# Six stacked part products in place of nine, and score and maximum products on opposite halves of the partitions

**Profiler page.** One profiled execution on the slowest core, in us unless ns is written; L12 is line 12 of the kernel. 1 busy time (PEld: TensorE's weight loads), 2 busy tenths in 40 slices (PEclk: granted clock), 3 DMA queues, 4 the chain that ended last, 5 costly groups with the idle time before them and its releaser, 6 DMA issues.

```text
span 1430.1 us, 28127 instructions
## 1 busy us (share of the span) xinstructions
PE 1383.3 (97%) x8192; PEld 665.9 (47%) x8192; DVE 1179.5 (82%) x2890; ACT 780.1 (55%) x1028; POOL 159.9 (11%) x459
## 2 busy tenths in 40 slices
PE   4999999999699999999999999999999999999998
PEld 2666666666233332333323332332322467767776
DVE  7878877777988888888888888888888587777775
ACT  3433333333177777777777777777777633323332
POOL 3011111111211111111111111111111000000000
PEclk9999999999799999999999999999999999999999
DMA  6000000000101111111111111111112210111000
GB/s 192 1 23 12 13 23 23 23 23 23 56 32 49 48 50 56 50 48 47 47 47 47 48 50 52 53 49 47 47 47 66 57 34 25 33 33 32 24 8 16
DMA packets 47014, 59.18 MB, mean 41 GB/s; under 512 B 8928, under 2 KB 25184, under 8 KB 46944
## 3 DMA queue, kind: packets, MB, share of 16 engines
q1 hardware_dynamic: 46944, 58.35, 12.9%
HBM read 32.51 MB, written 25.43 MB: 41 GB/s over the span
## 4 chain that ended last, share of the span: by engine, by line
PE 89%; DVE 6%; issue 2%; DMA 1%; SPq 0%; ACT 0%; DVEq 0%; ACTq 0%
PE ps L763 20%; PE ps L903 17%; PE ps L866 17%; PE ps L887 15%; PE ps L750 14%; PE ps L720 2%; DVE mx L1234 1%; DVE X L1088 1%; PE ps L740 1%; PE ps L684 1%; PE ps L876 1%; DVE act L1076 1%; PE ps L727 0%; PE ps L757 0%; DMA o_parts<-ot 0%
## 5 line engine op out<-in xcount | busy, mean ns | idle before, releaser
L1234 DVE TENSOR_REDUCE mx<-ps 128x1 f32<-128x512 f32 x1024 | 640.2, 684 | 83.5 <-PE ps L866 78.1
L657 ACT ACTIVATE probs<-ps 128x1024 f32<-128x1024 f32 x512 | 501.6, 1019 | 189.8 <-PE ps L887 189.6
L866 PE MATMUL ps<-K,Q 96*128 96x512 bf16 x1008 | 389.0, 387 | 4.0 <-DVE mx L1234 4.0
L887 PE MATMUL ps<-Q,K 99*128 99x512 bf16 x1024 | 387.3, 381 | 0.3 <-ACT probs L657 0.3
L588 ACT ACTIVATE sg<-ps,unscale 128x512 f32<-128x512 f32 x256 | 173.8, 687 | 309.7 <-PE ps L763 282.1
L903 PE MATMUL ps<-probs,vh 128*32 128x512 f32 x2048 | 272.6, 604 | 0.6 <-ACT probs L657 0.6
L750 PEld LDWEIGHTS ps<-w,act 128*128 128x128 f32 x2048 | 247.9, 192 | 17.1
L866 PEld LDWEIGHTS ps<-K,Q 96*128 96x128 bf16 x1008 | 98.0, 97 | 332.3 <-DVE mx L1234 273.5
L750 PE MATMUL ps<-w,act 128*128 128x128 f32 x2048 | 249.0, 275 | 0.0
L1076 DVE SCALAR_TENSOR_TENSOR act<-ps,unscale,sg 128x512 f32<-128x512 f32 x256 | 183.3, 745 | 58.1 <-PE ps L763 17.9
L763 PE MATMUL ps<-x_hi,w_hi 128*128 128x512 f16 x512 | 194.9, 381 | 11.8 <-DVE act L1076 7.7
(11 more groups left out here) (88 smaller groups left out, 623.0 us busy)
## 6 DMA issues: line engine op xcount, KB each, us to landing
o_parts<-ot SPq DMA_DIRECT2D x64, 256.0 KB, 3.7
Q<-q_stack SPq DMA_DIRECT2D x64, 144.0 KB
K<-k_stack SPq DMA_DIRECT2D x192, 48.0 KB
att<-o_parts SPq DMA_DIRECT2D x16, 256.0 KB, 3.6
q_stack<-parts SPq DMA_DIRECT2D x24, 128.0 KB, 2.3
k_stack<-parts SPq DMA_DIRECT2D x24, 128.0 KB, 2.3
probs<-w_in SPq DMA_DIRECT2D x8, 256.0 KB, 4.7
rden<-rdens SPq DMA_DIRECT2D x8, 256.0 KB, 4.0
```

The costliest lines, as they stand in the source:

```text
L657: nc.scalar.activation(probs[:, kb % PSLOTS, :], score[kb % 2].rearrange("p a b -> p (a b)"), ACT.Exp, scale=SCALE).then_inc(probs_ready, 1)
L866: nc.tensor.matmul(maxps[bank], Q[0:FILLED, u, t * P:(t + 1) * P], K[0:FILLED, u, half * CH:(half + 1) * CH], start=True, stop=True).then_ ...
L887: last = nc.tensor.matmul(score[kb % 2][:, j, :], K[0:ROWS, u, kb * P:(kb + 1) * P], Q[0:ROWS, u, j * CH:(j + 1) * CH], start=True, stop=True)
L1234: nc.vector.tensor_reduce(mx[:, u % 2, i % 2, i // 2:i // 2 + 1], bank, AX_X, ALU.max).then_inc(max_read, 1)
```

**Timings so far.**

| what | value |
|---|---|
| median of three runs | 1433.43 us (1431.8, 1433.43, 1436.04) |
| the profiled execution's own time | one execution like these, with no time of its own beside its span |
| its span | 1430.1 us |
| TensorE busy | 1383.3 us, 97% |
| VectorE busy | 1179.5 us, 82% |
| ScalarE busy | 780.1 us, 55% |
| chain that ended last, TensorE's share | 89% |
| the same chain by line: value products L903, maximum products L866, score products L887 | 17%, 17%, 15% |
| mean granted TensorE clock | 0.993 of full speed |

**Reference program.**

```python
x = x + 0.5 * ffn(layernorm(x))          # x: (4, 1024, 128) float32
x = x + attention(layernorm(x))
x = x + 0.5 * ffn(layernorm(x))

def attention(x):                        # 16 heads of 8 dimensions
    q, k, v = split(x @ qkv_w + qkv_b)
    q, k = rotary(q), rotary(k)
    scores = einsum('bhqd,bhkd->bhqk', q, k) * 8 ** -0.5
    return softmax(scores) @ v @ out_w + out_b

def ffn(x):                              # 8 experts, the 2 best of each token weighted
    val, gate = split(einsum('nc,efc->nef', x, W1))      # 256 + 256
    return sum over experts of weight * (val * silu(gate)) @ W2
```

**Patch.** The stack holds the products of parts (0,0), (0,1), (0,2), (1,0), (1,1), (2,0): 48 rows of 8 dimensions each, and 51 with the maximum. The products (1,2), (2,1) and (2,2) are left out. Each part is stored as often as the stack has it, so that a head's stack is loaded with one transfer for queries and one for keys. The four slots of loaded heads lie two on partitions 0 to 63 and two on partitions 64 to 127, so that heads n and n+2 are on opposite halves. In the order of TensorE the maximum product stands ahead of the value products rather than behind them.

```diff
@@ -47,9 +47,12 @@
 NH = B * H
 KB = T // P
 PARTS = 3
-STACK = PARTS * PARTS * HD
-FILLED = 96
-ROWS = FILLED + PARTS
+K_PARTS = (0, 0, 0, 1, 1, 2)
+Q_PARTS = (0, 1, 2, 0, 1, 0)
+GROUPS = len(K_PARTS)
+STACK = GROUPS * HD
+ROWS = STACK + PARTS
+HALF = 64
 PAIRS = KB // 2
 VW = 32
 PIECE = H * CH // P
@@ -107,8 +110,8 @@
 
 
 def build(nc, x_in, qkv_w, qkv_b, v_b, out_w, out_b, wr_t, w1_in, w2_t, cos_t, sin_t, out):
-    q_stack = nc.dram_tensor("q_stack", (NH, PARTS, HD, T), BF16).ap()
-    k_stack = nc.dram_tensor("k_stack", (NH, PARTS, HD, T), BF16).ap()
+    q_stack = nc.dram_tensor("q_stack", (NH, STACK, T), BF16).ap()
+    k_stack = nc.dram_tensor("k_stack", (NH, STACK, T), BF16).ap()
     rdens = nc.dram_tensor("rdens", (NCH, H, CH), F32).ap()
     o_parts = nc.dram_tensor("o_parts", (NH, P, CH), F32).ap()
     with ExitStack() as ctx:
@@ -173,8 +176,10 @@
         rest = sb("rest", [P, 2, CH])
         parts = sb("parts", [P, 2, PARTS, CH], BF16)
 
-        Q = sb("Q", [P, QSLOTS, T], BF16)
-        K = sb("K", [P, QSLOTS, T], BF16)
+        Q_all = sb("Q", [P, QSLOTS // 2, T], BF16)
+        K_all = sb("K", [P, QSLOTS // 2, T], BF16)
+        Q = [Q_all[u // 2 * HALF:(u // 2 + 1) * HALF, u % 2, :] for u in range(QSLOTS)]
+        K = [K_all[u // 2 * HALF:(u // 2 + 1) * HALF, u % 2, :] for u in range(QSLOTS)]
         probs = sb("probs", [P, PSLOTS, T])
 
         w1_rows = [probs[:, e // 2, e % 2 * 2 * F:(e % 2 + 1) * 2 * F].rearrange("p (k d) -> p k d", k=BLK)
@@ -309,10 +314,10 @@
 
 
             def store_parts(r, u):
-                for w, stack in ((0, q_stack), (1, k_stack)):
+                for w, stack, which in ((0, q_stack, Q_PARTS), (1, k_stack, K_PARTS)):
                     sp.wait_ge(lo_ready, 4 * r + 2 * u + w + 1)
-                    for i in range(PARTS):
-                        dst = stack[bass.ds(r * H, H), i, :, u * CH:(u + 1) * CH]
+                    for g, i in enumerate(which):
+                        dst = stack[bass.ds(r * H, H), g * HD:(g + 1) * HD, u * CH:(u + 1) * CH]
                         sp.dma_start(dst, parts[:, w, i, :]).then_inc(stored[w], 16)
 
 
@@ -323,25 +328,22 @@
                     store_parts(r, u)
             store_parts(NCH // CPB - 1, 0)
             for w in range(2):
-                sp.wait_ge(stored[w], 16 * PARTS * (NCH - 1))
+                sp.wait_ge(stored[w], 16 * GROUPS * (NCH - 1))
 
 
             def load_head(r, u):
                 n = QSLOTS * r + u
 
                 at_least(sp, probs_used, PAIRS * (n - QSLOTS + 1))
-                q_part = q_stack[bass.ds(n, 1)].rearrange("n i d t -> n (i d) t").to_broadcast((PARTS, PARTS * HD, T))
-                sp.dma_start(Q[0:STACK, u, :], q_part).then_inc(head_loaded[u], 16)
-                for j in range(PARTS):
-                    at = j * PARTS * HD
-                    sp.dma_start(K[at:at + PARTS * HD, u, :],
-                                 k_stack[bass.ds(n, 1), j, :, :].to_broadcast((PARTS, HD, T))).then_inc(head_loaded[u], 16)
+                for tile, stack in ((Q, q_stack), (K, k_stack)):
+                    sp.dma_start(tile[u][0:STACK, :],
+                                 stack[bass.ds(n, 1)].rearrange("n s t -> (n s) t")).then_inc(head_loaded[u], 16)
 
 
             def load_mrow(r, u):
                 n = QSLOTS * r + u
                 sp.wait_ge(mrow_ready, n + 1)
-                sp.dma_start(Q[FILLED:ROWS, u, :].rearrange("p (t c) -> p t c", t=KB),
+                sp.dma_start(Q[u][STACK:ROWS, :].rearrange("p (t c) -> p t c", t=KB),
                              mrow[:, u % 2, :]).then_inc(mrow_loaded[u], 16)
 
             def store_o(r, u):
@@ -359,7 +361,7 @@
             store_parts(NCH // CPB - 1, 1)
             load_mrow(0, 0)
             for w in range(2):
-                sp.wait_ge(stored[w], 16 * PARTS * NCH)
+                sp.wait_ge(stored[w], 16 * GROUPS * NCH)
 
             def head(r, u, load=True, rows=True):
 
@@ -452,9 +454,8 @@
             nc.gpsimd.tensor_copy(identb[:], ident[:]).then_inc(consts_ready, 1)
 
             seq.then(nc.gpsimd.memset(vh[:], 1.0))
-            seq.then(nc.gpsimd.memset(Q[64:96, :, :], 0.0))
-            seq.then(nc.gpsimd.memset(K[64:96, :, :], 0.0))
-            nc.gpsimd.memset(K[96:P, :, :], 1.0).then_inc(stacks_ready, 1)
+            seq.then(nc.gpsimd.memset(K_all[32:HALF, :, :], 1.0))
+            nc.gpsimd.memset(K_all[HALF + 32:P, :, :], 1.0).then_inc(stacks_ready, 1)
             pool.wait_ge(stacks_ready, 1)
 
 
@@ -566,7 +567,7 @@
             def hi_part(c, w):
                 sc.wait_ge(rot_sum, 2 * c + w + 1)
 
-                at_least(sc, stored[w], 16 * PARTS * c)
+                at_least(sc, stored[w], 16 * GROUPS * c)
                 nc.scalar.activation(parts[:, w, 0, :], qf[:, w, :], ACT.Copy).then_inc(hi_ready, 1)
 
             def mid_part(c, w):
@@ -830,14 +831,14 @@
 
 
                 at_least(pe, max_read, i - FIRST_BANKS + 1)
-                nc.tensor.matmul(first_maxps[i % FIRST_BANKS], Q[0:FILLED, 0, i // 2 * P:(i // 2 + 1) * P],
-                                 K[0:FILLED, 0, i % 2 * CH:(i % 2 + 1) * CH], start=True, stop=True).then_inc(max_in_psum, 1)
+                nc.tensor.matmul(first_maxps[i % FIRST_BANKS], Q[0][0:STACK, i // 2 * P:(i // 2 + 1) * P],
+                                 K[0][0:STACK, i % 2 * CH:(i % 2 + 1) * CH], start=True, stop=True).then_inc(max_in_psum, 1)
 
 
             pe.wait_ge(silu_done, 2 * E * NCH)
             pe.wait_ge(act_ready, 2 * E * NCH)
             pe.wait_ge(acc_done, E * NCH)
-            pe.wait_ge(head_loaded[0], 16 * (1 + PARTS))
+            pe.wait_ge(head_loaded[0], 32)
             for i in range(HALVES):
                 if i == FIRST_BANKS:
                     x2_transposes(NCH - 1)
@@ -858,13 +859,13 @@
                     before = max(b for b in range(HALVES) if MAX_BANK[b] == bank) - HALVES
                 n = QSLOTS * r + u
                 if i == 0:
-                    pe.wait_ge(head_loaded[u], 16 * (1 + PARTS) * (r + 1))
+                    pe.wait_ge(head_loaded[u], 32 * (r + 1))
 
                 at_least(pe, max_read, HALVES * n + before + 1)
                 if bank == MT_BANK and before < MT_AT <= i:
                     at_least(pe, mrow_ready, n)
-                nc.tensor.matmul(maxps[bank], Q[0:FILLED, u, t * P:(t + 1) * P],
-                                 K[0:FILLED, u, half * CH:(half + 1) * CH], start=True, stop=True).then_inc(max_in_psum, 1)
+                nc.tensor.matmul(maxps[bank], Q[u][0:STACK, t * P:(t + 1) * P],
+                                 K[u][0:STACK, half * CH:(half + 1) * CH], start=True, stop=True).then_inc(max_in_psum, 1)
 
             def max_transpose(r, u, maxes=True):
 
@@ -884,8 +885,8 @@
                 if j == 0:
 
                     at_least(pe, probs_ready, g - 1)
-                last = nc.tensor.matmul(score[kb % 2][:, j, :], K[0:ROWS, u, kb * P:(kb + 1) * P],
-                                        Q[0:ROWS, u, j * CH:(j + 1) * CH], start=True, stop=True)
+                last = nc.tensor.matmul(score[kb % 2][:, j, :], K[u][0:ROWS, kb * P:(kb + 1) * P],
+                                        Q[u][0:ROWS, j * CH:(j + 1) * CH], start=True, stop=True)
                 if j == 1:
                     last.then_inc(scores_in_psum, 1)
 
@@ -919,12 +920,12 @@
                         if 2 * kb + j == MT_AT and row:
                             max_transpose(r + (u + 1) // QSLOTS, (u + 1) % QSLOTS, maxes)
 
+                        if maxes:
+                            max_scores(r + (u + 2) // QSLOTS, (u + 2) % QSLOTS, 2 * kb + j)
                         if j == 1 and kb % 2 and kb >= 3:
                             weigh_values(r, u, kb // 2 - 1)
                         elif j == 1 and kb == 1 and not first:
                             weigh_values(r + (u - 1) // QSLOTS, (u - 1) % QSLOTS, PAIRS - 1)
-                        if maxes:
-                            max_scores(r + (u + 2) // QSLOTS, (u + 2) % QSLOTS, 2 * kb + j)
                     if early == 0 and kb == 2:
 
                         pe.wait_ge(max_read, HALVES * NH)
```

**Predicted.** TensorE limits attention before the change and VectorE after it: at most 82 us can go, less 12 to 25 us of VectorE idle, a gain of about 65 us, to 1368 us, range 1352 to 1403.

**After the run.** New time over old: 0.984, so faster.

| | before | after |
|---|---|---|
| median of the runs | 1432.97 us | 1410.7 us (1408.22 to 1411.14) |
| ratio to before, 95% interval | | 0.984 [0.9826, 0.9854] |
| span of the profiled execution | 1430.1 us | 1408.9 us |
| first hidden product of the first feed-forward layer | 21.8 us | 15.1 us |
| first score product | 389.9 us | 386.6 us |

The kernel is faster by 22 us where 65 were forecast. Of the 21.2 us between the spans, attention gave 19.3; 3.3 are won by the time the first score product starts; 1.4 were lost behind attention. The first hidden product comes 6.7 us earlier, so 3.4 of these were lost again ahead of attention.

A forecast was written before the change was run, and what follows sets the result against it.

The forecast's parts named there:

- TensorE runs products on different halves of the rows at the same time: Attention: score product of head n and maximum product of head n+2 overlap, four pairs at about 0.22 us each.
- VectorE then sets the pace, and at most 82 us can go: Attention: a head takes 11.49 us, VectorE alone needs 10.17; over 62 heads at most 82 us can go.
- VectorE would idle 0.05 to 0.1 us per two key blocks: Attention: idle time left on VectorE despite 1.87 us of maxima in three banks, 12 to 25 us in all.
- the switch: Attention, TensorE: 0.10 us more on the first product behind the value products, per two key blocks.
- The first maxima and the feed-forward layers stay as they are: Outside the main attention loop: first maxima already at VectorE's pace and feed-forward stages unchanged, so no gain there.
- The way to the other side: Attention: halves don't overlap, each alternation costs 0.10 us, 198 us in all, about 1630 us; chance of slower 0.07.

**Why the prediction was wrong.**

The measured outcome is a gain of 22 us, from 1433.0 to 1410.7 us, where 65 were forecast. The main cause of the shortfall is a part of the change that the prediction passed over: the maximum product was put ahead of the value products. With that order alone put back the kernel took 1376.0 us, 35 us less, a gain of 57 to 59 us on before and inside the range that was forecast. The waits stand at two places of each head, where a maximum product directly ahead of value products has to reuse the PSUM bank of the one two back, though there are three banks; with a longer distance at those places and the order as changed the kernel took even less, 1366.4 us.

- **TensorE runs products on different halves of the rows at the same time.** Right, though no row of before showed it. Pairs start within 0.01 us of each other and 0.22 us behind the last pair. With the products spread over all rows again, by loading each stack twice, and the order of work and the six groups kept, the kernel took 1476.9 us (its scores come out doubled), 66 us more than with the halves. That this is near the forecast of 65 is chance: the forecast was against the kernel before, and this one is 44 us slower than that. With the halves in the order of work of before the gain was 57 to 59 us. The Trainium skill, "TensorE: Matmul & The Clock Gate", in the part on packing small matmuls, states that matmuls at different row positions of the array overlap and gives 3.07 times for four of them; by this case's trace two halves give twice the rate within a run of pairs.
- **VectorE then sets the pace, and at most 82 us can go.** Right as a bound: a head took 11.49 us, VectorE's own work is 10.17, and 62 heads have maxima beside them. After the change VectorE still idled, so it did not set the pace alone; with the waits mended a head took 10.46 us.
- **VectorE would idle 0.05 to 0.1 us per two key blocks, 12 to 25 us in all, since three banks hold 1.87 us of maxima.** This is the step that failed. The idle time was 1.06 us a head, 0.26 per two key blocks, 66 us over 62 heads, and 82 - 66 = 16 us was left; with VectorE's own work at 10.10 us in place of 10.17 it comes to 20, and the trace has 19.3 for attention.

  The prediction set 1.87 us of stored maxima against the value products, the switch and the 0.4 us until the next maximum product can be read, which add up to 1.5 us by its own terms (0.99 + 0.10 + 0.4). Two things were passed over. With the new order the waiting maximum product itself, 0.39 us ahead of the value products, belongs to the sum: from the release of its bank 1.85 us pass until VectorE can read the next one. And three banks hold 1.87 us only where a maximum product uses the bank of the one three back. Of the four maximum products of a head that stand directly ahead of value products, two use the bank of the one two back: the last, and the one behind the transpose, which takes a turn of a bank itself. There the maximum product waits for VectorE, the value products wait behind it in program order with no need of it, and from the release of the bank VectorE has only 1.24 us of work, two maxima, against the 1.85 us; the difference is the gap of 0.61.

  Giving the last maximum product another bank took 22 us off the changed kernel, and moving the transpose two products earlier as well took 44 us off, to 1366.4 us. The bank list has four maximum products at the distance of two in each of the three kernels; only how many of them stand directly ahead of value products changed, from two to one to none. In the last kernel a head's sixteen maxima run in 10.19 us without a gap in three heads of four. The diff and the bank list had this before any run: the sum treated all places of a head as the average one.
- **The first maxima and the feed-forward layers stay as they are.** Wrong: the stretch ahead of attention changed, both ways. Before, two operations of VectorE on four elements took 3.15 and 3.53 us while GpSimd filled 32 x 4096 elements at a time; with the change's shorter fills they took 0.80 and 0.17 us. With the fills lengthened again the kernel took 1417.5 us, 6.8 us more, and its first hidden product started at 21.7 us, as before the change. The other way, the stretch from the first hidden to the first score product takes 371.5 us in place of 368.1, with the granted clock at 0.50 from 360 to 370 us where it was 0.91 and 0.75 before; why is not shown. So without the shorter fills the gain would have been about 15 us. By the Trainium skill, "SBUF — State Buffer", in the section on who interferes with whom, a tensor_scalar may use a port pair that it shares with GpSimd, and the one that comes second is held until the other's instruction ends, while a tensor_reduce on this chip never is; the trace agrees, since the operations end with the fills, while a reduction of 512 elements that runs during a fill takes 0.69 us, as the reductions of that size do in attention.
- **The way to the other side, 0.10 us for each alternation between the halves.** It did not happen: no gap stands between products on opposite halves. The 0.10 us stays where the array is divided by columns for the value products, where the chain has 0.32 us for the product behind them, as before.

What stays open: the 1.4 us lost behind attention and the 3.4 us lost ahead of it, why the gap at a head's end comes back in one head of four, what the last 0.28 us of idle in a head of the fastest kernel wait for, and how much the order alone costs with nine groups and the loads of before, which wasn't tried.

**What to carry to other kernels.**

An engine that works in program order passes a wait on to everything behind it: put the instruction that may have to wait for a buffer behind the independent work, and not ahead of it. When a change moves the limit from one engine to the next, the buffers between them have to be counted at the place of the cycle where a wait holds up the most, including the turns that a transpose or another guest takes, and not on the average. And a change to the setup can move the start of the kernel: compare the two traces there as well before the whole difference is put down to the main loop.
